# Top-32 attention stage: choices in pairs, joined value and output weights, norm on GpSimd, statistics in three parts

### What does this kernel compute?

```python
q = query @ Wq.T + bq          # query = layernorm(x)
k = mem_state @ Wk.T + bk      # mem_state = ctx_1024, 512 rows a batch
v = mem_state @ Wv.T + bv
scores = jnp.einsum('btd,bsd->bts', q, k) * scale
vals, idx = jax.lax.top_k(scores, top_k)                 # top_k = 32
masked = jnp.full_like(scores, -jnp.inf)
scores = masked.at[b_ix, t_ix, idx].set(vals)
attn = jax.nn.softmax(scores, axis=-1)
ctx = jnp.einsum('bts,bsd->btd', attn, v)
return ctx @ Wo.T + bo
...
x = x + jnp.tanh(g_xattn[2]) * _L2_xattn_ref(_layernorm(x, axis=-1), ctx_1024, 32, ...)
```

### What was edited?

`load_transposed` goes; Wq, Wk and Wo come turned from the host's layout. Wv and Wo are multiplied on TensorE at the start, and the bias of v goes through Wo into the output bias. Statistics are taken of batch 0, of batches 1 to 3 and of batches 4 to 7 in turn; norm and addition of the output bias are GpSimd's; two tiles are chosen in alternate steps; output and residual go by tile. The turned context has two buffers, loops are unrolled, and keys, turned norm, queries and values share one PSUM tile. The stage ahead loads x of batches 0 to 3 back; that of 4 to 7 is loaded in this stage.

```diff
-        WqT, WkT, WvT, WoT = load_transposed(nc, g, sb, ps, sem, "t2", [d["W" + n] for n in "qkvo"])
+    parts = ((0, 1), (1, B // 2), (B // 2, B))
+        pA, pB = ps("t2_pA", [P, 2, 512]), ps("t2_pB", [P, NC, S])
...
+            @block.gpsimd
+            def _(pool):
+                for n in range(B):
+                    pool.wait_ge(s.stat, 1 + [lo <= n < hi for lo, hi in parts].index(True))
+                    wait(pool, s.xT, n)
+                    for t in range(NT):
+                        i = n * NT + t
+                        last = nc.gpsimd.tensor_scalar(xn[:, t, :], g.x[:, i, :], w.mean[:, i:i + 1], w.rstd[:, i:i + 1],
+                                                       ALU.subtract, ALU.mult)
...
+                    nc.gpsimd.tensor_tensor(x, x, bo[:].unsqueeze(1).broadcast_to([P, NT, D]), ALU.add).then_inc(s.xb, 1)
...
+                make_k(0)
+                turn_x(0)
+                joined_weights()
+                make_q(0)
+                make_v(0)
+                scores(0, 0)
+                scores(0, 1)
+                for k in range(B):
+                    if k > 0:
+                        turn_probs(k - 1, 2)
+                        turn_probs(k - 1, 3)
+                    if k + 1 < B:
+                        make_k(k + 1)
+                    if k > 0:
+                        output(k - 1, 2)
+                        output(k - 1, 3)
+                    scores(k, 2)
+                    scores(k, 3)
+                    if k + 1 < B:
                         turn_x(k + 1)
+                    turn_probs(k, 0)
+                    turn_probs(k, 1)
+                    if k + 1 < B:
+                        make_q(k + 1)
+                    output(k, 0)
+                    output(k, 1)
+                    if k + 1 < B:
+                        make_v(k + 1)
+                        scores(k + 1, 0)
+                        scores(k + 1, 1)
...
+                    for m in range(1, NR):
+                        for j in range(2):
...
+                            top[j] = marked(nc.vector.max(best[:, j, m], work[:, j, (m - 1) % 2]))
+                        for j in range(2):
+                            dve.wait_ge(s.dve, top[j])
+                            left[j] = marked(nc.vector.match_replace(work[:, j, m % 2], best[:, j, m],
+                                                                     work[:, j, (m - 1) % 2], TAKEN))
...
+                for k in range(B):
+                    choose_two(k, 0)
+                    if k == 0:
+                        stats(*parts[2])
+                    else:
+                        add_two(k - 1, 2)
+                    choose_two(k, 2)
+                    add_two(k, 0)
+                add_two(B - 1, 2)
```

More of the change, by code:

```diff
@@ L1160, in _ @@
                     rms_finish(nc, go, a.w)
[L1163 to L1195, removed]
 def top_attention(nc, g, sem):
@@ L1201, in top_attention @@
     SCALE = float(D) ** -0.5
+    tgate = g.tg[:, 0, 2:3]
+    given = {k[3:]: v for k, v in g.dram.items() if k.startswith("t2_")}
     d = {k[9:]: v for k, v in g.dram.items() if k.startswith("L2_xattn_")}
-    names = ("load", "bo", "dve", "xn", "kv", "xT", "xTc", "q", "k", "v", "qf", "kf", "vc", "sc", "top", "bias", "exp",
-             "read", "p", "pT", "pTc", "o", "oc", "y", "x",
-             "passed", "stats")
+    names = ("key_in", "query_in", "out_in", "x_in", "kv0", "kv1", "dve", "stat", "bv", "w", "wc", "bo", "xn", "xb", "k", "kf", "xT",
+             "xTc", "q", "qf", "v", "vc", "sc", "bias", "read", "exp", "p", "pT", "pTc", "pv", "x")
@@ L1206, in top_attention, with wait @@
     Sems = namedtuple("Sems", names)
     s = Sems(*(sem("t2_" + n) for n in names))
+    came = s.kv0, s.kv1
+    parts = ((0, 1), (1, B // 2), (B // 2, B))
+    def wait(eng, semaphore, value):
+        if value > 0:
+            eng.wait_ge(semaphore, value)
     with ExitStack() as ctx:
         sb, ps = allocators(nc, ctx)
-        WqT, WkT, WvT, WoT = load_transposed(nc, g, sb, ps, sem, "t2", [d["W" + n] for n in "qkvo"])
-        bq, bk = sb("t2_bq", [P, NC]), sb("t2_bk", [P, NC])
-        bv, bo = sb("t2_bv", [P, D]), sb("t2_bo", [P, D])
+        WqT, WkT, WoT, Wv, Wvo = (sb("t2_" + n, [P, NC, D]) for n in ("WqT", "WkT", "WoT", "Wv", "Wvo"))
+        bq, bk, bv = (sb("t2_" + n, [P, NC]) for n in ("bq", "bk", "bv"))
+        bvs, bo = sb("t2_bvs", [P, NC, P]), sb("t2_bo", [P, D])
@@ L1233, in run @@
[L1233 to L1247, removed]
+        best, work = sb("t2_best", [P, 2, NR, ROUND]), sb("t2_work", [P, 2, 2, S])
@@ L1251, in _ @@
             def _(sp):
-                for t, n in ((bq, "bq"), (bk, "bk")):
[L1253 to L1266, removed]
+                def load_ctx(n):
+                    wait(sp, s.v, n - 1)
+                    sp.dma_start(kvT[:, n % 2], batch_of(g.d_ctxT, n)).then_inc(came[n % 2], 16)
+                sp.dma_start(WkT[:], by_rows(given["WkT"])).then_inc(s.key_in, 16)
+                load_ctx(0)
+                sp.dma_start(WqT[:], by_rows(given["WqT"])).then_inc(s.query_in, 16)
@@ new lines, in _ @@
+                sp.dma_start(bo[:], row_of(d["bo"])).then_inc(s.out_in, 16)
+                for n in range(B // 2, B):
+                    sp.dma_start(batch(g.x, n), g.d_x1[n * S:n * S + S, :].rearrange("(t p) d -> p t d", p=P)
+                                 ).then_inc(s.x_in, 16)
+                for n in range(1, B):
+                    load_ctx(n)
+            @block.gpsimd
[7 more added lines that the diff above has]
+                                                       ALU.subtract, ALU.mult)
+                    last.then_inc(s.xn, 1)
+                    pool.wait_ge(s.xn, n + 1)
+                    pool.wait_ge(s.bo, 2)
+                    x = batch(g.x, n)
+                    nc.gpsimd.tensor_tensor(x, x, bo[:].unsqueeze(1).broadcast_to([P, NT, D]), ALU.add).then_inc(s.xb, 1)
@@ L1275, in project, with make_k @@
                     return last
+                def make_k(n):
+                    if n == 0:
+                        pe.wait_ge(s.key_in, 16)
+                    pe.wait_ge(came[n % 2], 16 * (n // 2) + 16)
+                    wait(pe, s.vc, n)
+                    project(WkT, kvT[:, n % 2]).then_inc(s.k, 1)
                 def turn_x(n):
                     pe.wait_ge(s.xn, n + 1)
-                    wait(pe, s.oc, n - 1)
+                    pe.wait_ge(s.kf, n + 1)
                     for c in range(NC):
@@ L1282, in turn_x @@
                         for t in range(NT):
-                            last = nc.tensor.transpose(pA[:, c, t * P:(t + 1) * P], xn[:, t, c * P:(c + 1) * P],
+                            last = nc.tensor.transpose(pB[:, c, t * P:(t + 1) * P], xn[:, t, c * P:(c + 1) * P],
                                                        g.ident[:])
                     last.then_inc(s.xT, 1)
[L1287 to L1290, removed]
@@ L1297, in make_v, with joined_weights @@
                                                     start=c == 0, stop=c == NC - 1)
                     last.then_inc(s.v, 1)
[L1300 to L1304, removed]
+                def joined_weights():
+                    pe.wait_ge(s.out_in, 64)
+                    for c in range(NC):
+                        for e in range(NC):
+                            nc.tensor.matmul(pA[:, 0, c * D:(c + 1) * D], Wv[:, e, c * P:(c + 1) * P], WoT[:, e, :],
+                                             start=e == 0, stop=e == NC - 1)
+                    pe.wait_ge(s.bv, 1)
+                    for e in range(NC):
+                        last = nc.tensor.matmul(pA[:, 1, 0:D], bvs[:, e, :], WoT[:, e, :], start=e == 0, stop=e == NC - 1)
+                    last.then_inc(s.w, 1)
@@ L1305, in scores @@
+                def scores(k, t):
+                    i = NT * k + t
                     if t == 0:
                         pe.wait_ge(s.qf, k + 1)
-                    wait(pe, s.exp, k * NT + t - 1)
-                    wait(pe, s.read, k * NT + t - 1)
+                    wait(pe, s.exp, i - 1)
+                    wait(pe, s.read, i - 1)
                     for c in range(NC):
-                        last = nc.tensor.matmul(pS[:, t % 2], qf[:, pk, c, t * P:(t + 1) * P], kf[:, pk, c, :],
+                        last = nc.tensor.matmul(pS[:, t % 2], qf[:, k % 2, c, t * P:(t + 1) * P], kf[:, k % 2, c, :],
@@ L1315, in turn_probs @@
                 def turn_probs(k, t):
-                    pe.wait_ge(s.p, k * NT + t + 1)
-                    wait(pe, s.pTc, k * NT + t - 1)
+                    i = NT * k + t
+                    pe.wait_ge(s.p, i + 1)
+                    wait(pe, s.pTc, i - 1)
                     for q in range(NT):
-                        last = nc.tensor.transpose(pT[:, t % 2, q * P:(q + 1) * P],
-                                                   Pm[:, t % 2, q * P:(q + 1) * P], g.ident[:])
```

(240 more changed lines are left out.)

81 lines of the change are left out of this document (28 added, 53 removed).

### Where does the old version spend its time?

One profiled execution on the slowest core, in us unless ns is written; L12 is line 12 of the kernel. 1 busy time (PEld: TensorE's weight loads), 2 busy tenths in 40 slices (PEclk: granted clock), 3 DMA queues, 4 the chain that ended last, 5 costly groups with the idle time before them and its releaser, 6 DMA issues. The chain is left out here.

```text
span 3906.9 us, 60337 instructions
## 1 busy us (share of the span) xinstructions
PE 3308.5 (85%) x21162; PEld 2128.5 (54%) x21162; DVE 2293.1 (59%) x5445; ACT 1494.9 (38%) x2154; POOL 799.8 (20%) x1085
## 2 busy tenths in 40 slices
PE   5698999799999499997599478779978999957993
PEld 5542333488888355665366244368855333336883
DVE  5889888331324657774411477745257988846234
ACT  0145777322233046663121122213414677713441
POOL 0100000011313300000366000014340000026636
PEclk9898999899999799997699799879989999968997
DMA  6173333113246172331544200023537222126776
GB/s 221 49 228 102 104 105 83 74 60 135 97 141 235 46 210 62 73 84 60 148 90 65 57 11 11 6 92 129 164 102 210 51 63 62 42 99 196 231 206 197
DMA packets 280703, 429.84 MB, mean 110 GB/s; under 512 B 45606, under 2 KB 204518, under 8 KB 279014
## 3 DMA queue, kind: packets, MB, share of 16 engines
q1 hardware_dynamic: 174806, 246.75, 22.1%
q0 software_dynamic: 38912, 92.32, 8.4%
q10 hardware_dynamic: 66704, 87.05, 6.4%
HBM read 239.21 MB, written 185.60 MB: 109 GB/s over the span
## 5 line engine op out<-in xcount | busy, mean ns | idle before, releaser
L1123 DVE TENSOR_REDUCE a_nm<-a_pR 128x1 f32<-128x512 f32 (+3 forms) x1536 | 869.9, 618 | 98.3 <-PE a_pR L952 50.4
L1074 ACT ACTIVATE a_P<-a_pST 128x1024 f32<-128x1024 f32 (+3 forms) x768 | 692.6, 916 | 329.9 <-PE a_pST L979 205.6
L952 PE MATMUL a_pR<-a_kl,a_ql 64*128 64x512 bf16 (+3 forms) x1536 | 545.5, 371 | 28.3 <-PEq L537 19.9
L973 PE MATMUL a_pST<-a_ql,a_kl 64*128 64x512 bf16 (+3 forms) x1536 | 425.1, 358 | 1.7 <-ACT a_P L1074 1.3
L979 PE MATMUL a_pST<-a_qr,a_kr 35*128 35x512 bf16 (+3 forms) x1536 | 419.0, 355 | 0.0
L952 PEld LDWEIGHTS a_pR<-a_kl,a_ql 64*128 64x128 bf16 x1536 | 144.4, 94 | 432.6 <-DVE a_nm L1123 245.2
L1020 PE MATMUL a_pO<-a_P,a_V 128*17 128x512 f32 (+3 forms) x3072 | 363.5, 545 | 1.4 <-ACT a_P L1074 1.3
L918 POOL CAST a_mm<-a_nm 128x16 bf16<-128x16 f32 x96 | 20.2, 211 | 1349.1 <-issue 942.9
L2662 PE MATMUL m0s_pY<-m0s_W,m0s_hT 128*128 x768 | 177.2, 385 | 0.2 <-issue 0.2
L979 PEld LDWEIGHTS a_pST<-a_qr,a_kr 35*128 35x128 bf16 x1536 | 142.5, 96 | 57.9 <-issue 1.8
L2121 PE MATMUL m3s_pH<-m3s_W,m3s_xTs 128*128 x704 | 172.1, 388 | 2.0 <-issue 1.9
(11 more groups left out here) (542 smaller groups left out, 6716.5 us busy)
## 6 DMA issues: line engine op xcount, KB each, us to landing
a_ql<-a_dq SPq DMA_DIRECT2D x192, 128.0 KB, 3.1
m0s_rows<-expert_rows SPq DMA_DIRECT2D x48, 512.0 KB, 4.1
m3s_rows<-expert_rows SPq DMA_DIRECT2D x88, 256.0 KB, 3.4
expert_y<-m3s_ysb ACTq DMA_DIRECT2D x88, 256.0 KB, 3.6
a_dq<-a_qp SPq DMA_DIRECT2D x72, 256.0 KB, 4.5
a_dk<-a_kp SPq DMA_DIRECT2D x72, 256.0 KB, 2.8
a_kl<-a_dk SPq DMA_DIRECT2D x96, 128.0 KB, 3.3
a_kl<-a_dk SPq DMA_DIRECT2D x192, 64.0 KB, 3.2
```

What stands on the lines that cost most here:

```text
L952: last = nc.tensor.matmul(o[:, 0:keys], a.ql[own_rows(j), slot, j // 2, t * P:(t + 1) * P], a.kl[own_rows(j), slot, j // 2, 0:keys], start ...
L973: nc.tensor.matmul(pST[:, pair, j, lo:S], a.kl[own_rows(j), n % RING, pair, kt * P:(kt + 1) * P], a.ql[own_rows(j), n % RING, pair, lo:S], ...
L1074: nc.scalar.activation(Pb[:, k % 2, 2 * pair:2 * pair + 2, lo:S], pST[:, pair, :, lo:S], ACT.Exp, scale=float(DH) ** -0.5).then_inc(s.exp, 1)
L1123: nc.vector.tensor_reduce(nm[:, step % 2, t, j:j + 1], bank(unit)[:, 0:keys], AX.X, ALU.max, negate=True).then_inc(s.used_dve, 1)
```

### How fast was the old version?

| | us |
|---|---|
| kernel, median of 3 runs | 3913.43 |
| profiled execution: time | 3908.63 |
| profiled execution: span | 3906.9 |
| TensorE busy (85% of the span) | 3308.5 |
| VectorE busy (59%) | 2293.1 |
| ScalarE busy (38%) | 1494.9 |
| GpSimd busy (20%) | 799.8 |
| mean granted TensorE clock | 0.916 |

### Did it help?

Run time went down by 3.3%.

The changed kernel takes 3782.81 us (median of 4 runs, 3778.2 to 3786.02) against 3913.72: a ratio of 0.967, with a 95% interval of 0.9659 to 0.9682. That is 131 us less, where 99 were forecast. The profiled execution took 3783.0 us, with a span of 3781.3, 125.6 less than the profiled one before (3908.63 us, 5.1 under the median of its kernel). Of this 124.1 lie in the stage, from its first weight load to the next stage's first statistics.

A forecast was written before the change was run, and what follows sets the result against it. VectorE's choice chain was taken to pace the eight rounds, with front and tail bounded separately. Rounds minus 64, front minus 26 and tail minus 9 sum to minus 99: 3815 us, between 3790 and 3850.

The forecast's parts named there:

- the rounds: The stage's eight batches between front and tail, paced by VectorE's choice chain: 313 us forecast to become 249, minus 64.
- Front: Stage start before the first choice: statistics of one batch instead of eight, pre-turned weights, later loads; 60 to about 34 us.
- Tail: Stage end, TensorE alone: two tiles' output with the residual instead of four tiles' two products, 9 us less.
- The third part of the statistics: Last statistics part, standing between two choices in the eight batches: adds about 9 us once.
- A pair's choice at 12.3 instead of 14.8 us: VectorE's choice in each batch: interleaving two tiles hides waits between dependent steps, saving 5 us a batch.
- Both being near, with evictions between, I take 30 a batch: Time per batch: TensorE and VectorE each need about 27 us, evictions come between, so 30 a batch, 240 in all.
- TensorE's need of about 27: TensorE's work per batch: without the separate output product, 3.7 us each, it needs about 27 us.
- The strongest slower way: In the eight batches, TensorE waits for the single PSUM buffer's evictions and pairs' probabilities: 46 us each, 3933 us; slower 0.03.

### Why was the prediction right in direction and missed in size?

The forecast was 3815 us, 99 less, within 3790 to 3850; the kernel took 3782.8, 131 less. Some 7 of the 131 lie outside the stage that was changed.

**The main cause.** The choice of the 32 best on VectorE, the path that set the rounds, became shorter by more than the forecast saw, until TensorE ran without a gap. Choosing the tiles of a pair one after the other again lengthened the stage by 34.7 us. Putting back, beside that, seven semaphore increments a tile, which the old loop had between its steps and the new one lacks, lengthened it by 62.0, half of the 124.1 that the whole change took off. Not all of the 62.0 is VectorE's own work: with the slower choice TensorE's scores came late again, at a granted clock of 0.92 in the middle batches, and VectorE waited for them.

**Front: 60 to about 34 us, minus 26.** Right: the first choice begins 25.2 us earlier. Statistics of one batch come first, and keys, turned norm and joined weights are made while VectorE takes the next three batches' (2181.14 to 2189.0).

**Tail: minus 9.** Right: 10.0 less between the last choice and the next stage's statistics.

**The third part of the statistics, between two choices, costs about 9 us once.** Right: from 2209.93 to 2219.31 us VectorE does nothing else, 9.4.

**A pair's choice at 12.3 instead of 14.8 us.** The mechanism was right, the size off: a tile's 7.43 us give 14.9 before, and the changed kernel needs 11.4 to its last step. The forecast read the whole distance between a dependent step (0.82 us after the one before) and an independent one (0.62) as the price of dependence. With the choices one by one and no increments it is 0.71, with the increments 0.82. About half of the visible gap was thus bookkeeping, increments that went with the old loop. And the step from a maximum to its replacement gained too: a round of both went from 1.74 us a tile (2342.33 to 2344.07 before) to 1.25 (half of 2224.47 to 2226.98), 0.49 less, where twice the 0.20 between 0.82 and 0.62 is 0.40. VectorE is busy 25.5 us a batch, not 27.

**"Both being near, with evictions between, I take 30 a batch."** This is the step that failed: the middle batches take 27.1 us, and over eight batches this is 23 of the 26 us by which the rounds beat the forecast. TensorE's need of about 27 was right, 26.99 us busy in a batch of 27.22, but the 3 us laid on top for two engines in each other's way do not show in the changed kernel. Its evictions lie under other work of TensorE, which waits for one only 0.23 us a batch. With the value product moved directly behind the query product, which uses the same buffer, TensorE idled 1.36 us and the stage grew by 11.4. The granted clock also rose, from 0.92 in the middle batches before to 1.00; what this alone gave no run separates. The Trainium skill, page TensorE: Matmul & The Clock Gate, section What's actually happening, says that the throttled state is the default and that activity releases it. The trace agrees: behind 15.12 us without work the stage's first key product took 5.50 us, at a granted clock of 0.50 in its first 2 us, and a later one 3.60 at 1.00.

**The pieces do not add.** With the norm back on VectorE, the stage of the changed kernel lost 3.8 us, and that of the kernel with the slow choice (one by one, with the increments) 0.8, since in both the work falls into a wait for scores. A second key product, 3.43 us a batch and so about the size of the saved output product, cost 22.4 us, because TensorE is now the slower engine. What the joined weights would save with the old choice was not run.

**What stays open.** Some 27 us of the rounds' 89.6 were not undone by a run. With choice, increments, norm and output bias all undone a middle batch takes 35.2 us, and before it took 40.9; the third part of the statistics, which only the changed kernel has in its rounds, hides some 9 us of this difference. In the trace before, VectorE adds the value bias in a middle batch for 1.14 us and waits 1.7 for the product ahead of it; in five batches it waits 1.6 to 1.7 us for the exponential of the second tile, and 0.7 to 3.3 for scores at the turn of a batch:

```profile
2366.62 1.23 DVE L1441 TENSOR_TENSOR t_V<-t_pA,t_bv 128x1024 f32<-128x1024 f32 x1 [1.69 <-PE t_pA L1296]
...
2395.68 0.69 DVE L1467 SCALAR_TENSOR_TENSOR t_Pm<-t_work,t_E 128x512 f32<-128x512 f32 x1 [1.57 <-ACT t_E L1378]
```

That these rows and TensorE's new order are the rest is argued, not shown. Front and tail were read from the traces and not undone by a run either.

The strongest slower way, rounds of 46 us a batch because TensorE waits for ScalarE's evictions of the one buffer, did not come. A weak form of it showed when the choices were one by one with the increments: the queries' eviction stood behind a late exponential, TensorE idled 4.83 us, VectorE waited 1.6 to 3.2 us for scores at each turn, and a batch took 35.1 us. There the two engines were in each other's way.

### What carries over to other kernels?

When two engines come near each other in need per round, first look in the program order whether every eviction lies under other work of the engine that waits for it. Where it did, the round was the larger need with almost no margin: 27.2 us with TensorE busy 27.0, and 28.1 with VectorE busy 27.8 once the norm was back on it. Where a slower choice uncovered an eviction, VectorE waited another 1.6 to 3.2 us a round for scores. Read a gap between dependent steps instruction by instruction: semaphore increments are not counted as busy, yet stand on the path. Work taken off an engine is worth what its next wait leaves of it, so undo parts from the fast kernel and from the slow one before saying what each is worth.

### What did the runs show of the hardware?

- Seven semaphore increments between VectorE's steps, for which nobody waits, cost 0.66 us a tile, about 0.09 each: 7.42 us with them, 6.76 without, in the same chain.
- A maximum that waits for the replacement directly before it started 0.71 us after it (the replacement takes 0.68), one of another tile 0.59 after. The Trainium skill, page VectorE: DVE Perf Modes, section The DRAIN you can't avoid, says that eight copies took as long with a semaphore after each as with one after the last, and that the semaphore costs nothing extra there. In this chain the wait for the step directly before costs 2.12 us a pair of tiles, and the measurement decides.
- After 1.36 us without work TensorE's value product took 3.72 us, at full clock. After 3.21 it took 3.72 in one batch and 5.24, at a granted clock of 0.69, in another. After 4.83 it took 5.83 at 0.62, so a part of it at the lower of the two clocks (1.2 instead of 2.4 GHz).
- GpSimd took 4.84 us for a norm that VectorE does in 1.37, and 2.36 for a bias of 1.23; VectorE's maxima of the work tile had the same median of 680 ns with these on GpSimd as with GpSimd idle.
